# Attention of a small vision transformer: query weights multiplied into the key weights, value weights applied where the heads are turned back

## The edit

The queries are no longer made. At the start TensorE multiplies, for each pair of heads, the key weights with the query weights, biases included as a row of ones, into one tile `wk`; with it the step K makes keys that are multiplied directly with the turned tokens, so that `qs` now holds what `xt` held (64 rows of each head: high, low, high, two rows of ones, of which the second is overwritten by the row maximum). The step V goes too: the normed tokens themselves are written into `vp` by VectorE, the attention runs on them, and OT, a transpose before, becomes a float32 matmul of `ots` with a block matrix `wv` of the value weights and biases (17 columns a head, the last the sum of the probabilities). VectorE writes the first gated product back into `bank_u` instead of `ga`, and U waits for the second product. The loads of the weights of the heads at the start are taken element by element, transposed. The order of all steps is another.

```diff
-MAX_ROW = 48
-PE_STAGES = dict(EM=1, MEAN=1, VAR=1, XT=2, Q=3, K=3, V=1, S1=6, MT=1, S2=6, PV=3, OT=2,
+MAX_ROW = 50
+ONES = 3 * DH
+VALUE = DH + 1
+PE_STAGES = dict(EM=1, MEAN=1, VAR=1, XT=2, K=3, S1=6, MT=1, S2=6, PV=3, OT=2,
...
 ORDER_OF_STEPS = """
-    b.OT/1 CB/0 a.Q/0 a.Q/1 a.Q/2 SPLIT/0 CB/1 b.LN2S CB/2 DN/13 SPLIT/1 U/2 CB/3 b.EM b.EM_END a.XS
...
+    b.S1/4 b.S1/5 DN/8 b.LN3S U/12 a.PV/0 a.PV/1 SPLIT/11 a.PV/2 b.LN3A b.MT G/13 a.OT/0 CB/11 a.OT/1
...
+    b.MEAN a.S1/1 DN/0 G/3 a.S1/2 b.VAR SPLIT/2 a.LQ U/3 a.S1/3 CB/5 a.KVT G/4 b.XT2 b.N1 CB/6 DN/1 U/4
...
         @block.sync
+            for m, (col, bias) in enumerate(((QW, bq), (KW, bk))):
+                for y in range(2):
+                    of_head = heads_of[m][DH * y:DH * y + DH, :, y, :]
+                    for j in range(6):
+                        r0, c0 = HEAD_ROWS * (j % 2) + DH * y, col + 96 * j + DH * y
+                        sp.dma_start(of_head[:, j, 0:DH], w_split[r0:r0 + DH, c0:c0 + DH].rearrange("e o -> o e"),
+                                     allow_slow_non_contiguous=True).then_inc(biases_in, 16)
...
         @block.scalar
             def x_out(i, a, k):
                 act.wait_ge(sem["XT"][a], nth("XT", i, k))
-                if used(i, a):
-                    act.wait_ge(sem["V"][1 - a], nth("V", i - 1 + a))
-                nc.scalar.activation(xt[a][:, 3 * k:3 * k + 3, :], turned(("XT", a, k)), ACT.Copy
+                if later(i):
+                    act.wait_ge(sem["S2"][a], nth("S2", i - 1, 5))
+                nc.scalar.activation(qs[a][:, 3 * k:3 * k + 3, :], turned(("XT", a, k)), ACT.Copy
                                      ).then_inc(sem["x_turned"][a], 1)
...
-            def high_of_q(i, a, k):
...
-            def values(i, a, k):
...
         @block.vector
-            for m in range(2):
-                link(nc.vector.tensor_tensor(low_rows[:, m:m + 1], low_rows[:, m:m + 1], head_mask[:, m:m + 1], ALU.mult))
-                for j in range(6):
-                    for g in range(3):
...
+            for rows in heads_of:
+                for copy in (1, 2):
+                    nc.vector.tensor_copy(rows[0:32, :, :, DH * copy:DH * copy + DH], rows[0:32, :, :, 0:DH]
+                                          ).then_inc(fold, 1)
...
-                nc.vector.scalar_tensor_tensor(out=xb[a][:, :, :], in0=xa[a][:, :, :], scalar=rstd[a][:, 0:1],
-                                               in1=lnb_sb[:, :, :], op0=ALU.mult, op1=ALU.add
+                nc.vector.scalar_tensor_tensor(out=vp[a][:, :, :, 0:DH],
+                                               in0=xa[a][:, :, :].rearrange("p t (h d) -> p t h d", d=DH),
+                                               scalar=rstd[a][:, 0:1],
+                                               in1=lnb_sb[:, :, :].rearrange("p t (h d) -> p t h d", d=DH),
+                                               op0=ALU.mult, op1=ALU.add
                                                ).then_inc(sem["normed"][a], 1)
-
-            def queries(i, a, k):
...
@@ gated @@
-                nc.vector.scalar_tensor_tensor(out=ub[u % 2][0:n, 0:FT], in0=bank_u[0:n, 0:FT],
+                nc.vector.scalar_tensor_tensor(out=bank_u[0:n, 0:FT], in0=bank_u[0:n, 0:FT],
                                                scalar=ubias[0:n, m:m + 1], in1=ga[u % 2][0:n, 0:FT],
                                                op0=ALU.add, op1=ALU.mult).then_inc(pair_sem["upped"], 1)
                 dve.wait_ge(pair_sem["upped"], nth("upped", j, u))
                 nc.vector.scalar_tensor_tensor(out=ub[u % 2][0:n, 0:FT], in0=th[u % 2][0:n, 0:FT], scalar=1.0,
-                                               in1=ub[u % 2][0:n, 0:FT], op0=ALU.add, op1=ALU.mult
+                                               in1=bank_u[0:n, 0:FT], op0=ALU.add, op1=ALU.mult
                                                ).then_inc(pair_sem["hidden"], 1)
...
         @block.tensor
+            pe.wait_ge(fold, 4)
+            for j in range(6):
+                last = mm(folded[j // 4][:, j % 4, :], heads_of[1][0:65, j, :, :].rearrange("p y e -> p (y e)"),
+                          heads_of[0][0:65, j, :, :].rearrange("p y e -> p (y e)"), start=True, stop=True)
+            last.then_inc(fold, 1)
...
-            def project(stage, m):
...
-            def project_v(i, a, k):
...
+            def project(i, a, k):
...
+                for y in range(2):
+                    j = 2 * k + y
+                    last = mm(ring_bank(step)[:, y * TC:(y + 1) * TC], wk[:, j, :], qs[a][:, j, :], start=True, stop=True)
+                last.then_inc(sem["K"][a], 1)
...
@@ turn_heads @@
-                    last = nc.tensor.transpose(ring_bank(step)[0:TR, 128 * g:128 * g + 128],
-                                               ots[a][:, g, t * TR:(t + 1) * TR], ident32)
+                    last = mm(ring_bank(step)[0:TR, 4 * VALUE * g:4 * VALUE * (g + 1)], ots[a][:, g, t * TR:(t + 1) * TR],
+                              wv[:, g, :, :].rearrange("p y e -> p (y e)"), start=True, stop=True)
...
@@ ffn_value @@
                 if u >= 1:
-                    pe.wait_ge(pair_sem["upped"], nth("upped", j, u - 1))
+                    pe.wait_ge(pair_sem["hidden"], nth("hidden", j, u - 1))
```

More of the change, by code:

```diff
@@ L58 @@
 HEAD_ROWS = 64
-MAX_ROW = 48
-PE_STAGES = dict(EM=1, MEAN=1, VAR=1, XT=2, Q=3, K=3, V=1, S1=6, MT=1, S2=6, PV=3, OT=2,
+MAX_ROW = 50
+ONES = 3 * DH
+VALUE = DH + 1
+PE_STAGES = dict(EM=1, MEAN=1, VAR=1, XT=2, K=3, S1=6, MT=1, S2=6, PV=3, OT=2,
                  XT2=1, KV=2, LQ=1, KVT=1, GW=1, Y=1, XT3=1, DT=1)
 MADE = dict(variance=2, ln2_rstd=RSQRT_STEPS + 2, ln3_rstd=RSQRT_STEPS + 2, tokens=2, neg_mean=3, rstd=RSQRT_STEPS, normed=1, x_high=1,
-            x_low=1, x_turned=2, q_high=3, q_made=3, k_high=3, k_made=3,
-            v_made=1, row_max=6, max_turned=1, probs=6, heads_out=3, recip=2,
+            x_low=1, x_turned=2, k_high=3, k_made=3,
+            row_max=6, max_turned=1, probs=6, heads_out=3, recip=2,
             heads=2, h1=2, h1_biased=1, ln2=6, ln2_high=1, ln2_low=2, x2_turned=1, kv=2,
@@ L74 @@
             tanh=14, gated=14, upped=14, hidden=14, hidden_high=14, hidden_low=14, down=2, stored=1)
-READ_BY = dict(EM="tokens", MEAN="neg_mean", VAR="variance", XT="x_turned", Q="q_made", K="k_made",
-               V="v_made", S1="row_max", MT="max_turned", S2="probs", PV="heads_out", OT="heads",
+READ_BY = dict(EM="tokens", MEAN="neg_mean", VAR="variance", XT="x_turned", K="k_made",
+               S1="row_max", MT="max_turned", S2="probs", PV="heads_out", OT="heads",
                XT2="x2_turned", KV="kv", LQ="gelu_q", KVT="gelu_kv", GW="kv_proj", Y="h2",
@@ L90 @@
 GATE_UNIT = 1
-WAITED = dict(Q=("x_turned",), K=("x_turned",), V=("x_turned",), MT=("row_max",), PV=("v_made", "probs"),
+WAITED = dict(K=("x_turned",), MT=("row_max",), PV=("probs",),
               OT=("heads_out",), KV=("x2_turned",), LQ=("x2_turned",), KVT=("kv",), Y=("kv_proj",),
@@ L98 @@
 ORDER_OF_STEPS = """
-    b.OT/1 CB/0 a.Q/0 a.Q/1 a.Q/2 SPLIT/0 CB/1 b.LN2S CB/2 DN/13 SPLIT/1 U/2 CB/3 b.EM b.EM_END a.XS
[L100 to L109, removed]
+    b.S1/4 b.S1/5 DN/8 b.LN3S U/12 a.PV/0 a.PV/1 SPLIT/11 a.PV/2 b.LN3A b.MT G/13 a.OT/0 CB/11 a.OT/1
+    a.XT3 U/13 a.EM b.S2/0 HL a.LN2S b.XT3 a.EM_END SPLIT/12 b.S2/1 RT ROUTE/0 G/0 U/0 a.LN2A DN/9
+    a.MEAN DN/10 b.S2/2 ROUTE/1 SPLIT/13 b.S2/3 G/1 DN/11 a.VAR DN/12 b.S2/4 b.S2/5 U/1 SPLIT/0 b.PV/0
+    a.N1 ROUTE/2 ROUTE/3 b.PV/1 b.PV/2 a.XT2 DN/13 b.OT/0 CT CB/0 a.XT b.OT/1 a.DT CB/1 a.XT/1 G/2
+    a.KV/0 CB/2 b.LN2S a.K/0 a.K/1 CB/3 b.EM CB/4 a.K/2 SPLIT/1 b.EM_END b.LN2A a.KV/1 a.S1/0 b.DT U/2
+    b.MEAN a.S1/1 DN/0 G/3 a.S1/2 b.VAR SPLIT/2 a.LQ U/3 a.S1/3 CB/5 a.KVT G/4 b.XT2 b.N1 CB/6 DN/1 U/4
+    SPLIT/3 b.KV/0 G/5 SPLIT/4 b.KV/1 b.XT a.KVM U/5 G/6 SPLIT/5 a.S1/4 b.XT/1 b.LQ U/6 G/7 a.S1/5 b.K/0
+    b.KVT U/7 b.K/1 a.MT b.KVM a.GW b.K/2 G/8 DN/2 b.GW SPLIT/6 SPLIT/7 CB/7 a.Y a.XS DN/3 U/8 b.S1/0
+    a.S2/0 DN/4 G/9 DN/5 a.S2/1 CB/8 a.S2/2 SPLIT/8 a.LN3S U/9 G/10 CB/9 a.S2/3 b.S1/1 DN/6 CB/10 U/10
+    SPLIT/9 a.S2/4 G/11 b.S1/2 b.S1/3 DN/7 U/11 b.Y a.LN3A SPLIT/10 a.S2/5 b.XS G/12
 """
@@ L130, in steps_before @@
     stage, a, k = step
-    image = ["XS", "EM", "EM_END", "MEAN", "VAR", "N1", "XT", "Q", "K", "V", "S1", "MT", "S2", "OT", "LN2S", "LN2A",
+    image = ["XS", "EM", "EM_END", "MEAN", "VAR", "N1", "XT", "K", "S1", "MT", "S2", "OT", "LN2S", "LN2A",
              "XT2", "KV", "LQ", "KVT", "KVM", "GW", "Y", "LN3S", "LN3A", "XT3"]
@@ L155, in steps_before @@
     if stage == "SPLIT":
-        return [("G", a + 1, 0) if a < UNITS - 1 else ("HL", 0, 0)]
+        return [("G", a + 1, 0) if a < UNITS - 1 else ("HL", 0, 0)] + ([("SPLIT", a - 1, 0)] if a else [])
     assert stage == "DN"
@@ L212, in vit_tower @@
         w_high, w_low = sb("w_high", [128, KEPT], F16), sb("w_low", [128, KEPT], F16)
-        wqk, wv = sb("wqk", [128, 2, 6, 2, HEAD_ROWS], F16), sb("wv", [128, 6, 32], F16)
```

(131 more changed lines are left out.)

29 lines of the change are left out of this document (7 added, 22 removed).

## The program it belongs to

```python
# tokens (n, 197, 192); 12 heads of 16; Wq, Wk, Wv are (12, 16, 16)
tokens = concat([class_token, patches @ W_map.T + b_map]) + positions
x  = (tokens - mean) / sqrt(var + 1e-5) * ln_w + ln_b        # mean and var of one whole image
xh = x.reshape(n, 197, 12, 16)
q = einsum('bshd,hed->bshe', xh, Wq) + bq
k = einsum('bshd,hed->bshe', xh, Wk) + bk
v = einsum('bshd,hed->bshe', xh, Wv) + bv
att = softmax(einsum('bshd,bthd->bhst', q, k) / 4)
tokens = tokens + einsum('bhst,bthd->bshd', att, v).reshape(n, 197, 192)
# then: a layer norm and a linear attention (gelu of q, gelu of k'v, a projection), a layer norm,
# a router over 16 experts with top 4, and
h = silu(x @ gWg + gbg) * (x @ gWu + gbu)     # 16 experts of 96, and one shared expert of 192
out = sum over experts of gate * (h @ gWd + gbd), plus the shared expert
```

## The kernel as it stood

| | |
|---|---|
| time, median of 3 runs | 4995.67 us (4991.75 to 4995.75) |
| the profiled execution's own time | 4991.83 us |
| its span in the trace | 4990.0 us |
| TensorE matmul (PE) busy | 4810.1 us, 96% |
| VectorE (DVE) busy | 4333.3 us, 87% |
| ScalarE (ACT) busy | 3681.1 us, 74% |
| GpSimd (POOL) busy | 2795.9 us, 56% |
| granted TensorE clock, mean | 0.992 of full |
| chain that ended last, by engine | PE 89%, DVE 6%, issue 4% |

### Profiler output for the unedited kernel

How to read it: one execution, slowest core, us unless ns; L and a number is a source line. 1 busy time by engine, 2 the same in 40 slices (tenths; PEclk the granted TensorE clock), 3 DMA queues, 4 the chain that set the end, 5 groups by cost and what they waited for, 6 DMA issues and landing times.

```text
span 4990.0 us, 133115 instructions
## 1 busy us (share of the span) xinstructions
PE 4810.1 (96%) x46464; PEld 3290.4 (66%) x46464; DVE 4333.3 (87%) x9213; ACT 3681.1 (74%) x7425; POOL 2795.9 (56%) x4068
## 2 busy tenths in 40 slices
PE   1899999999999999999999999999999999999998
PEld 1566666666666666666666666666666666666665
DVE  5689889888888889889889889889888898888886
ACT  1677777777777777777777777777777777777774
POOL 1455555655655555555555555555555555555554
PEclk8899999999999999999999999999999999999999
DMA  2112112112112112111111111121121121121111
GB/s 89 36 44 65 54 45 66 52 47 66 50 49 66 50 50 63 51 51 57 54 53 56 51 59 56 50 59 56 50 59 56 48 61 56 46 64 55 44 46 48
DMA packets 240408, 272.07 MB, mean 55 GB/s; under 512 B 33153, under 2 KB 232584, under 8 KB 239496
## 3 DMA queue, kind: packets, MB, share of 16 engines
q1 hardware_dynamic: 239752, 263.57, 18.0%
HBM read 241.56 MB, written 21.27 MB: 53 GB/s over the span
## 4 chain that ended last, share of the span: by engine, by line
PE 89%; DVE 6%; issue 4%; DMA 1%; ACT 0%; SPq 0%; POOLq 0%; POOL 0%; DVEq 0%; ACTq 0%
PE bank_g L1179 15%; PE bank_u L1179 14%; PE ring L1179 7%; PE ring L1305 6%; PE ring L1263 5%; PE ring L1289 4%; PE bank_d L1453 3%; PE bank_d L1457 3%; PE bank_d L1456 3%; PE bank_d L1455 3%; PE bank_d L1454 3%; PE ring L1214 3%; PE ring L1192 2%; PE ring L1194 2%; PE ring L1193 2%
## 5 line engine op out<-in xcount | busy, mean ns | idle before, releaser
L639 POOL TENSOR_TENSOR hid<-ga,hid 128x394 f16<-128x394 f32 (+1 forms) x896 | 849.5, 948 | 667.0 <-ACT hid L846 553.2
L974 DVE TENSOR_REDUCE mx<-ring 100x4 f16<-100x788 f32 x768 | 751.1, 978 | 217.7 <-PE ring L1263 206.9
L1151 DVE SCALAR_TENSOR_TENSOR ga<-th,ga 128x394 f32<-128x394 f32 (+1 forms) x896 | 842.7, 940 | 30.7
L719 ACT ACTIVATE probs<-ring 100x800 f32<-100x800 f32 x768 | 620.6, 834 | 182.3 <-PE ring L1289 177.8
L1179 PE MATMUL bank_g<-xp,w_high 128*128 128x394 f16 x2688 | 745.1, 331 | 9.6 <-DVE ga L1128 8.6
L1179 PE MATMUL bank_u<-xp,w_high 128*128 128x394 f16 x2688 | 744.1, 331 | 0.8 <-DVE ga L1147 0.8
L830 ACT ACTIVATE th<-bank_g,half_gbias 128x394 f32<-128x394 f32 (+1 forms) x896 | 527.7, 589 | 237.8 <-PE bank_g L1179 228.4
L1179 PE MATMUL bank_g<-xp,w_low 128*128 128x394 f16 x1792 | 591.4, 330 | 0.0
L1179 PE MATMUL bank_u<-xp,w_low 128*128 128x394 f16 x1792 | 591.2, 330 | 0.0
L1147 DVE SCALAR_TENSOR_TENSOR ga<-bank_u,ubias,ga 128x394 f32<-128x394 f32 (+1 forms) x896 | 552.9, 617 | 39.7 <-PE bank_u L1179 28.6
L1128 DVE SCALAR_TENSOR_TENSOR ga<-bank_g,gbias,cs 128x394 f32<-128x394 f32 x768 | 474.0, 617 | 39.6 <-ACT th L830 26.1
(11 more groups left out here) (225 smaller groups left out, 13156.1 us busy)
## 6 DMA issues: line engine op xcount, KB each, us to landing
xin<-in_x SPq DMA_DIRECT2D x128, 600.0 KB, 4.6
cs<-gates_turned SPq DMA_DIRECT2D x512, 147.8 KB, 3.0
cs<-gates_turned SPq DMA_DIRECT2D x512, 98.5 KB, 3.1
cs<-gates_turned SPq DMA_DIRECT2D x512, 49.2 KB, 2.7
out<-res SPq DMA_DIRECT2D x64, 300.0 KB
qs<-mxt SPq DMA_DIRECT2D x256, 2.3 KB
probs<-in_w_split SPq DMA_DIRECT2D x1, 1728.0 KB, 8.8
gates_turned<-ct SPq DMA_DIRECT2D x64, 24.6 KB, 1.5
```

The costliest lines, as they stand in the source:

```text
L639: nc.gpsimd.tensor_tensor(hid[0:n, u % HID_SLOTS, 1, 0:FT], ub[u % 2][0:n, 0:FT], hid[0:n, u % HID_SLOTS, 0, 0:FT], ALU.subtract).then_inc ...
L719: nc.scalar.activation(probs[0:TR, 2 * j:2 * j + 2, :, :].rearrange("p h t n -> p h (t n)"), ring_both(("S2", a, j))[0:TR, :, 0:2 * TC], A ...
L974: nc.vector.tensor_reduce(mx[a][:, :, 2 * j:2 * j + 2].rearrange("p t y -> p y t"), ring_both(("S1", a, j))[0:TR, :, 0:2 * TC].rearrange(" ...
L1151: nc.vector.scalar_tensor_tensor(out=ub[u % 2][0:n, 0:FT], in0=th[u % 2][0:n, 0:FT], scalar=1.0, in1=ub[u % 2][0:n, 0:FT], op0=ALU.add, op ...
```

## A guess before measuring

The prediction took TensorE to bound the kernel and summed 4995.7 - 67 (Q) - 69 (V) - 37 (wait ahead of V) - 10 (start) = 4812 us. It forecast 4810 us, 8 times in 10 between 4770 and 4855.

## Measured

Run time stayed within half a per cent, down by 0.31%.

The changed kernel takes 4976.4 us (median of 6 runs, 4971.2 to 4982.1) against 4991.2 us of the kernel before in the same comparison: ratio 0.9969, 95% interval 0.9957 to 0.9982. It takes 0.3% less time, which is clear of the noise but small enough to call the two kernels the same at a line of 2%; 3.7% was forecast.

What follows compares the result with a forecast made beforehand.

Steps and rivals of the forecast that it cites:

- TensorE bounds the kernel, and time moves by what leaves its queue: Whole kernel: TensorE is busy 4810 of 4990 us and carries 89% of the chain of waits, so its queue sets the time.
- nearly all idle time of TensorE lay ahead of the first embedding: At the start of the kernel: nearly all that TensorE idles was claimed to lie before the first embedding.
- Q and V take 136 us, and the wait ahead of V 37 us: Steps Q and V in TensorE's queue: removal saves 67 us and 69 us, plus 37 us of waiting for the keys' bank.
- OT costs the same as a matmul: Step OT: float32 matmuls of 68 columns taken as equal to the 110 ns transposes, within 10 us in all.
- The start gives 10 us: Start of the kernel: copies dropped, against element-by-element loads that may land late, counted as 10 us of gain.
- The small waits may change either way, and were counted as none: TensorE's remaining small waits under the new order: may change either way, counted as none.
- The held bank of U as the way to a slower kernel: Rival: `bank_u` held 0.9 us longer; 0.25 us of waiting in 896 units costs 224 us, about 5035 us; slower 0.03.
- the shorter product, which the forecast held to be off the path: VectorE's second gated product, 913 ns, should get shorter reading one operand from PSUM, but is not on the path.

## Looking back

### Why the prediction was wrong: the matmuls went, the gate rows came late

**Main cause.** The gain was there, and the new order of steps gave most of it back through the DMA queue. One queue carries the next images, the row maxima and the gate rows, in the order of the list. The new list puts the loads of the gate rows for the last expert units behind the load of the next images and behind the row maxima, each of which holds the queue until another engine is ready. VectorE waited 291 us for gate rows, twice in each pair (9.7 us in the kernel before), and TensorE 100 us, once in each pair and 1.6 us each time, for the product that VectorE could not make. With nothing changed but the places of these loads, the four compute engines running the same instruction streams, the kernel took 4831 us instead of 4976 us, VectorE's wait was 5.6 us and TensorE's 4.8 us. That is 145 us, ten times what the change had gained.

**TensorE bounds the kernel, and time moves by what leaves its queue.** Right as to the bound, with a condition that the forecast passed over: TensorE must then find its operands ready. It was busy for 116 us less and idle for 96 us more (180 to 276 us), and the span is 20 us shorter. 20 us of waiting ahead of the first embedding and 37 us ahead of V went, 57 us in all; what came was 100 us at the bank of G, up from 9, and 51 us ahead of the scores. The forecast also said that nearly all idle time of TensorE lay ahead of the first embedding. That was a misreading: it was 84 us of 180 us.

**Q and V take 136 us, and the wait ahead of V 37 us.** Right. The trace gives the terms when the times from each matmul's start to the next start are added up, waits left out: Q and K took 141 us and K alone takes 68 us in the changed kernel, so Q was worth 73 us (67 forecast); V took 71 us (69 forecast); the wait is gone.

**OT costs the same as a matmul.** Wrong. The reason given was that the stationary tile is the same; but a float32 matmul is issued as two, 1536 records for 768 matmuls, and six of them take 1.03 us from start to start where six transposes took 0.66 us. Over 128 images that is 47 us. With the transposes put back alone, value weights left out, the kernel with the gate rows early and one more step moved took 38 us less (4803.3 against 4840.9 us). The trace of before showed it: the eight records of the step that multiplies keys and values (KVT) are four matmuls, and took 0.87 us, 218 ns for each matmul. The Trainium skill, "FP8 and Floating Point Precision", "TensorE Precision Notes", says that true FP32 takes 4 passes through the array; by that a matmul of 68 columns costs 272 column steps, an estimate of 113 ns at 2.4 GHz. The trace agrees that it is more than one pass, two records, and has 172 ns for such a matmul, so the measured time decides.

**The start gives 10 us.** It gave 20 us: the first embedding starts after 45.5 us of waiting, 2.9 us of the weight product and 15.8 us more of waiting, 64 us, where it started at 84 us. The element-wise loads of the weights were not late.

**The small waits may change either way, and were counted as none.** This is the step that failed. The forecast took the order as something that shifts small waits of TensorE, and looked only at TensorE's queue. The queue that came to matter was another one, the DMA queue, and its order was not held against the time at which each load is wanted. A sign of it was in the trace of before: its DMA queue waited 479 us for GpSimd ahead of the next images and 1333 us for the row maxima, and whatever stands behind one of these is held until that engine gets there. The order was worth more than waits, too: the same matmuls follow each other at other distances in it, as told under what stays open.

**The sum without the late loads.** With the loads early the kernel is 162 us faster than the kernel before it was compared with (4992.8 to 4831.1 us), against a forecast of 183 us, and 4831 us lies inside the range that was forecast. That is in part luck. With OT and the start as measured (47 us lost, 20 us gained) the terms make 146 us, and 34 us of new waiting ahead of the scores come off that. What made up for it stood in no term: start to start, the score products S1 took 23 us less than before the change and the down products of the experts 16 us less, while the embedding took 13 us more and the scores S2 10 us more.

**The held bank of U as the way to a slower kernel.** The forecast's rival was that U would wait while its bank is held through VectorE's second product. The mechanism exists, but it depends on the order. With the old order and the product in PSUM TensorE waited 57 us for the second product and its weight loads 141 us, and the kernel took 4959 us; with the product in SBUF again it took 4927 us. In the new order, gate rows early, the weight loads waited 5 us, and the product in PSUM is worth 44 us (4874.8 us with it in SBUF, 4831.1 us in PSUM). So the shorter product, which the forecast held to be off the path, is on it in this order. VectorE's second product takes 566 ns there instead of 771 ns; in the old order the SBUF form took 913 ns. The traces show what the difference hangs on. With both inputs in SBUF it took 571 ns each of the 201 times that no instruction of GpSimd ran beside it in the new order, and 834 ns on average the 631 times that one did; in the kernel before 820 of 832 had one beside them. With one input in PSUM it took 565 to 568 ns either way. The Trainium skill, "SBUF — State Buffer", "Who interferes with whom", says that a VectorE instruction with two inputs in SBUF contends with a GpSimd instruction that reads SBUF; the traces agree with that, though no run here stopped GpSimd.

**What stays open.** With the old order, the folded weights and the first product in SBUF the kernel took 4927 us, 96 us more than the new order with the loads early and the product in PSUM. The traces say where it lies: TensorE idles for 37 us more, 57 us of that kernel's idle time being at the bank of G, where VectorE is behind (it lost 64 us to late gate rows in that run, and its second products took 905 ns); and from start to start the score products S1 take 24 us more (237 against 213 us), the keys 18 us (86 against 68 us) and the down products 16 us (731 against 715 us), with smaller terms both ways. Why the same matmuls stand further apart in one order than in the other was not traced to a cause. It also means that what Q is worth depends on the order: 55 us in the old one (141 us for Q and K, 86 us for K), 73 us in the new one. Of the 51 us ahead of the scores, 17 went with the early loads, and moving the step whose bank they wait for only moved the wait (4840.9 us, 10 us slower). An order free of it was not tried.

### What to carry to other kernels

When a change comes with a new order of the work, compare the order of the DMA queue by itself: for each load, what stands ahead of it in that queue and which engine that waits for. Behind a transfer that waited for another engine, one load held VectorE for 2.3 us here, the time of 14 matmuls of 394 columns (0.17 us each from start to start). And count records, not source lines: a float32 matmul is two of them. A product that reads both inputs from SBUF has no one length either: measure it in the order in which it will run.

### What the runs showed of the hardware

A float32 matmul of 68 columns took 172 ns from start to start (two records of 86 ns), a float32 transpose of 128 columns 110 ns, so the shorter matmul is the dearer one. A VectorE product of 394 columns with both inputs in SBUF took 571 ns with no GpSimd instruction beside it and up to 2.2 us with one; its mean was 913 ns in the kernel before and 771 ns in the new order. With one input in PSUM it took 566 ns whether GpSimd ran or not. Written to PSUM instead of SBUF, the first product took 629 ns instead of 617 ns. The same matmul of the keys (128 rows, 200 columns) took 89 ns from start to start in the new order and 112 ns in the old one, for a reason that stays open.
